# Epsilon of a layer norm moved from POOL into VectorE's addition of two chunks of squares, in every second block

## The diff under test

In odd blocks POOL's addition of epsilon is left out; the counter that it raised is raised by hand. VectorE's addition of the two chunks of squares becomes an operation with a scalar that also adds `LN_EPS * C / 128` (2e-5) to each of the 128 partitions of the sum; summed with 1/256 this is epsilon. Even blocks keep POOL's addition.

```diff
-            def rstd_of(q, b, r):
+            def rstd_of(q, i, b, r):
                 wait_block(pool, s_sumT, q, b)
                 wait_block(pool, s_m2, q, b)
                 nc.gpsimd.tensor_tensor(vstep[:, r, :], stats_of(r, 16), mean2[:, r, :], ALU.subtract).then_inc(s_v, 1)
                 wait_block(pool, s_v, q, b)
-                nc.gpsimd.tensor_tensor(vstep[:, r, :], vstep[:, r, :], eps4[:, :], ALU.add).then_inc(s_ve, 1)
-                wait_block(pool, s_ve, q, b)
+                if adds_squares(i - b):
+                    pool.sem_inc(s_ve, 1)
+                else:
+                    nc.gpsimd.tensor_tensor(vstep[:, r, :], vstep[:, r, :], eps4[:, :], ALU.add).then_inc(s_ve, 1)
+                    wait_block(pool, s_ve, q, b)
                 wait_block(pool, s_fac, q, b + 2)
                 nc.gpsimd.tensor_tensor(rstep[:, r, :], vstep[:, r, :], mhalf[:, :], ALU.pow).then_inc(s_rs, 1)
...
                 if lagged(q, 2):
-                    rstd_of(q, 2, (i - 2) % 2)
+                    rstd_of(q, i, 2, (i - 2) % 2)
...
                 if adds_squares(i - 1):
                     wait_block(dve, s_sq, q, 1)
-                    nc.vector.tensor_tensor(sqT[:, (i - 1) % 2, 0, :], psQ, sqT[:, (i - 1) % 2, 0, :], ALU.add).then_inc(s_sqp, 1)
+                    nc.vector.scalar_tensor_tensor(out=sqT[:, (i - 1) % 2, 0, :], in0=psQ, scalar=LN_EPS * C / 128,
+                                                   in1=sqT[:, (i - 1) % 2, 0, :], op0=ALU.add, op1=ALU.add).then_inc(s_sqp, 1)
                 else:
                     dve.sem_inc(s_sqp, 1)
```

## The program it belongs to

```python
def _layernorm(x, w, bias):
    mu = jnp.mean(x, axis=-1, keepdims=True)
    var = jnp.mean(jnp.square(x - mu), axis=-1, keepdims=True)
    return (x - mu) * jax.lax.rsqrt(var + EPS) * w + bias

def step(h, _):
    h = h + 0.01 * jnp.tanh(h)
    h = h * jax.nn.sigmoid(h)
    h = _layernorm(h, ln_w, ln_b)
    h = jnp.einsum('bsc,dc->bsd', h, W) + b
    return (h, None)
x, _ = jax.lax.scan(step, x, None, length=N_ITERS)      # N_ITERS = 30, EPS = 1e-05
```

## The kernel as it stood

| | us |
|---|---|
| median of 3 runs | 1387.37 (1385.29 to 1387.91) |
| the profiled execution, its own time | 1387.45 |
| its span in the profile | 1385.6 |
| TensorE busy | 1208.0 (87%) |
| POOL busy | 1152.6 (83%) |
| VectorE (DVE) busy | 1009.2 (73%) |
| ScalarE (ACT) busy | 773.6 (56%) |

### Its profile

One profiled execution on the slowest core, in us unless ns is written; L12 is line 12 of the kernel. 1 busy time (PEld: TensorE's weight loads), 2 busy tenths in 40 slices (PEclk: granted clock), 3 DMA queues, 4 the chain that ended last, 5 costly groups with the idle time before them and its releaser, 6 DMA issues.

```text
span 1385.6 us, 33323 instructions
## 1 busy us (share of the span) xinstructions
PE 1208.0 (87%) x10912; PEld 868.6 (63%) x10913; DVE 1009.2 (73%) x1934; ACT 773.6 (56%) x1533; POOL 1152.6 (83%) x1350
## 2 busy tenths in 40 slices
PE   0888888788778878589999999999999999999998
PEld 0777777777677768455555555555555555555556
DVE  8443333333333336889999999999999999999986
ACT  4100000000000003879999999999999999999982
POOL 4777777777777773599999999999999999999996
PEclk9655555555555558799999999999999999999999
DMA  8333333333333330000000000000000000000003
GB/s 240 107 107 105 106 107 104 106 107 105 106 107 105 105 107 12 1 1 2 0 0 0 0 0 0 0 0 0 0 0 0 0 0 0 0 0 0 0 1 94
DMA packets 24244, 63.64 MB, mean 46 GB/s; under 512 B 7561, under 2 KB 9268, under 8 KB 24150
## 3 DMA queue, kind: packets, MB, share of 16 engines
q0 software_dynamic: 18816, 51.41, 13.0%
q1 hardware_dynamic: 4894, 10.72, 2.6%
q10 hardware_dynamic: 442, 0.65, 0.2%
HBM read 56.33 MB, written 6.41 MB: 45 GB/s over the span
## 4 chain that ended last, share of the span: by engine, by line
PE 43%; POOL 32%; issue 15%; ACT 4%; DVE 3%; DMA 1%; POOLq 1%; ACTq 0%; DVEq 0%
PE ps L972 26%; POOL gath L383 25%; PE ps L833 7%; PE ps L1013 7%; ACT numT L520 4%; POOL rstep L427 3%; PE ps L988 1%; POOL x_sb L406 1%; DMA x_sb<-in_x_dram 1%; PE ps L888 1%; PE ps L938 1%; POOL vstep L424 1%; POOL vstep L422 1%; DVE x_sb L747 1%; DVE y_sb L740 0%
## 5 line engine op out<-in xcount | busy, mean ns | idle before, releaser
L383 POOL DMA_INDIRECT gath<-ln_scratch,idx x392 | 371.4, 947 | 126.3 <-issue 120.2
L888 PE MATMUL ps<-onehot,gath 128*128 128x64 f32 x1568 | 339.0, 402 | 93.7 <-DVE onehot L680 64.9
L888 PEld LDWEIGHTS ps<-onehot,gath 128*128 128x128 f32 x1568 | 329.5, 313 | 114.1 <-DVE onehot L680 75.7
L432 POOL TENSOR_TENSOR gath<-work,iota_f 128x896 f16<-128x896 f32 x210 | 398.4, 1897 | 0.7 <-DVE iota_f L801 0.7
L972 PE MATMUL ps<-iota_f,w 128*128 128x448 f16 x1624 | 375.5, 354 | 0.0
L508 ACT ACTIVATE gath<-ps,bcol 128x448 f32<-128x448 f32 x406 | 254.8, 628 | 79.9 <-PE ps L972 79.9
L483 ACT COPY lnT<-ps 128x224 f32<-128x224 f32 x28 | 9.7, 346 | 455.0 <-PE ps L833 455.0
L520 ACT ACTIVATE numT<-gath,bcol 128x448 f32<-128x448 f32 x406 | 246.8, 657 | 0.0
L972 PEld LDWEIGHTS ps<-iota_f,w 128*128 128x128 f16 x1624 | 159.4, 98 | 114.7 <-issue 2.0
L790 DVE TENSOR_TENSOR work<-numT,ps 128x896 f32<-128x896 f32 x210 | 225.0, 1072 | 6.0 <-PE ps L833 6.0
L427 POOL TENSOR_TENSOR rstep<-vstep,mhalf 128x4 f32<-128x4 f32 x210 | 212.2, 1011 | 18.8 <-POOL vstep L424 4.6
(11 more groups left out here) (125 smaller groups left out, 1104.5 us busy)
## 6 DMA issues: line engine op xcount, KB each, us to landing
gath<-ln_scratch,idx POOLq DMA_INDIRECT x392, 2.8
ln_scratch<-work SPq DMA_DIRECT2D x7, 448.0 KB, 6.2
x_sb<-in_x_dram SPq DMA_DIRECT2D x7, 384.0 KB, 7.7
out_dram<-x_sb SPq DMA_DIRECT2D x7, 384.0 KB
x_sb<-in_x_dram ACTq DMA_DIRECT2D x7, 60.0 KB, 8.5
out_dram<-x_sb SPq DMA_DIRECT2D x7, 60.0 KB
w_raw<-in_L_gnn_W_self_dram SPq DMA_DIRECT2D x1, 256.0 KB, 11.6
w_raw<-in_L_gnn_W_neigh_dram SPq DMA_DIRECT2D x1, 256.0 KB, 11.9
```

Source lines behind the costliest of these rows:

```text
L383: nc.gpsimd.indirect_dma_start(out=gath[:, r, :], out_offset=None, in_=ln1_dram[:, :], in_offset=bass.IndirectOffsetOnAxis(ap=idx[:, r:r + ...
L432: nc.gpsimd.tensor_tensor(loT[:, g, :, :], hnT[:, g, :, :], hiT[:, g, :, :], ALU.subtract).then_inc(s_lo, 1)
L888: mm = nc.tensor.matmul(psB[:, j % 2, c * W:(c + 1) * W], rows, onehot[:, j % 2, h, :], start=(h == 0), stop=(h == 1))
```

## Measured

Run time stayed within half a per cent, down by 0.49%.

| | before | after |
|---|---|---|
| median of 6 runs each, us | 1385.46 (1384.61 to 1387.91) | 1379.11 (1376.39 to 1379.36) |
| span of the profiled execution, us | 1385.6 | 1374.6 |
| POOL busy, us | 1152.6 | 1133.5 |
| VectorE busy, us | 1009.2 | 1009.6 |

The ratio is 0.9951, with a 95% interval of 0.9941 to 0.9961: 0.5% faster, about 6.8 us of 1385.46 (the two medians lie 6.4 us apart). The sign and the range of the prediction hold; the gain is half of the 14 us that were forecast.

A forecast was written before the change was run, and what follows sets the result against it. TensorE sets the pace, held up by POOL in 45 slots with the SiLU addition: 45 x 0.28 = 12.6 us directly, about 14 us with POOL's earlier arrival, giving 1373.5 us, range 1366 to 1383.

The forecast's parts named there:

- The way to a slower kernel that I named: VectorE's fused addition costs 676 ns, 6.7 us over 105 blocks, making VectorE the path: about 1394 us; slower by over 0.2%: 0.06.
- A little more than the direct part: Odd slots without the SiLU addition: POOL gains 0.28 us, reaches the next SiLU addition earlier; about 14 us instead of 12.6.
- the direct part: POOL's chain in the 45 slots with the SiLU addition: 0.28 us off each, 12.6 us; ceiling 18 us.

## Looking back

### Why the gain was half of the forecast

The kernel became 0.5% faster, ratio 0.9951 (0.9941 to 0.9961), some 6.8 us, because three slots in fourteen, those where POOL adds the two chunks of SiLU ahead of the variance chain, hold TensorE up for 0.22 us each instead of 0.40 us. The forecast was 14 us. What is missing is, first, a counter raised that stayed in POOL's chain and gives back 0.10 us of the 0.28 us a slot (4.6 us in the thirty steps), and second, some 1.4 us that I added for slots in which nothing was to be gained; the rest, about 1 us, lies within a difference of some 2 us between the clock times (6.8 us) and the steps in the trace (8.9 us), which stays open. Point by point:

- **Where the time was lost: right.** I said that TensorE sets the pace and waits for POOL's power of -0.5 only in the slots with the SiLU addition. With the change made in the blocks of these slots alone (1, 5 and 9 of fourteen), the kernel took 1379.90 us, ratio 0.9944 (0.993 to 0.9958), and TensorE's idle time before the factor transposes (the TensorE operations that spread the result of the power over the partitions) in 700 to 1330 us was 8.0 us, as with the whole change (8.1 us). Taking the operation out of the other four odd blocks too bought nothing.
- **What VectorE would pay: the bound held, and nothing was paid.** I allowed at most 0.03 us more for each of 105 operations. The addition with a scalar took 611 ns for 448 elements, the plain one 612 ns, and with VectorE's part alone the time did not move: ratio 1.0 (0.9991 to 1.001). The way to a slower kernel that I named, VectorE as the path, does not occur.
- **What comes off POOL's chain: mis-sized, and this is the main step that failed.** I counted 0.28 us for each slot with the SiLU addition, from the start of the epsilon addition to the start of the power. The change took that operation out and left a counter raised in its place, between the subtraction and the power, which I priced at zero. It costs about 0.10 us: in the slots with the SiLU addition the power starts 0.37 to 0.39 us after the subtraction's start, where an operation that simply follows starts after 0.27 to 0.29 us. So 0.18 us came off (from the start of the SiLU addition to that of the power it is 1.48 us instead of 1.66 us), and 45 x 0.18 = 8.1 us stand against the 8.9 us that the steps gained in the trace (768.7 us to 759.8 us from the first to the last SiLU addition).
- **The cause, shown from both sides.** With the same count raised ahead of the subtraction, the power followed after 0.28 us, TensorE's stall in each of the three slots fell by another 0.10 us (from 0.19, 0.26 and 0.20 us to 0.09, 0.17 and 0.09 us), and the kernel took 1373.45 us, ratio 0.9896 (0.9881 to 0.9911): 14 us, the gain of the forecast. With a second count behind the first, the power followed after 0.46 us and the stalls rose, in 700 to 1330 us, from 8.1 us to 11.0 us; the time, 1380.94 us, is not apart from that of the changed kernel by more than the runs scatter.
- **"A little more than the direct part": wrong.** I expected POOL's gain in the other odd slots to let it arrive earlier at the next SiLU addition. That addition starts 0.12 to 0.14 us after the end of ScalarE's SiLU in all these kernels, however early POOL is ready, so there was nothing to gain. With the count ahead of the subtraction, where the whole 0.28 us came off, a turn of 14 slots fell from 52.05 us to 51.22 us: 0.83 us, three times 0.28 us and nothing beyond. That this kernel came out at the forecast's 14 us, and not at the 45 x 0.28 = 12.6 us of the direct part, is luck: in the trace its steps gained 13.5 us, and most of what goes beyond the direct part lies in the first turn.

POOL's operations here are kept apart by semaphores. The Trainium skill says when that is needed ("GPSIMD Engine Reference", section 2.1 Instruction dispatch): the cores of that engine start on the next instruction without waiting for each other, so one that reads partitions which a different core wrote in the instruction before needs a wait on its producer's semaphore. The operations of this chain work on the same partitions from one to the next, so this rule alone does not ask for the waits; no run here left them out. The trace shows what such a step costs: 0.20 us for an operation on 128 x 4 elements, 0.28 us from its start to that of the next that waits for it. So taking out a small operation does save more than its busy time, and the count that replaced it gave a third of that back.

### What to carry to other kernels

When an operation is taken out of a chain, price what is left in its place, too: an instruction that only raises a counter is not counted as busy, but between two dependent operations it delays the second, here by about 0.10 us. Put such a count where its engine is still working on the operation ahead. And where an engine is late only in some slots, take the work out of these: the same operation removed elsewhere moved nothing here, as the start of the late work was set by another engine. A view that lists idle time can leave out short gaps: take the gap from starts and ends before a stall is called gone.

### What the runs showed of the hardware

A counter raised by hand on POOL cost 0.08 to 0.10 us behind an operation whose result had just been waited for (in the slots with the SiLU addition 0.28 us from start to start with none, 0.38 us with one, 0.46 us with two), and nothing visible ahead of the subtraction, where POOL was still busy with the operation before (the subtraction started 1.09 to 1.11 us after the start of the SiLU addition, with and without the count there). This is compatible with what the Trainium skill says in "Advanced Engine Details and Errata", section Sequencer Loop: the sequencer pushes an engine's instructions into a queue, where they wait for their semaphores, and other instructions can be read and queued while its microcode executes one. That the count's cost is the sequencer's own time is an inference; the runs show the position and the size alone.

VectorE's addition of two operands and a constant from PSUM took the same time as the addition without the constant, 611 and 612 ns for 128 x 448 elements in f32.
